# A transformer block on one core: GpSimd's norms add a negated mean, the residual's copy waits for the normed rows, a table load and a cast change place

### Which function is being tuned?

```python
# attention block, on _layernorm(x)
scores = jnp.einsum('bthd,bshd->bhts', q, k) * softmax_scale      # 16 heads of 16
attention = jax.nn.softmax(scores, axis=-2)
post = jnp.einsum('bhts,bshd->bthd', attention, v)
post = jax.nn.gelu(post, approximate=False)
post = post / math.sqrt(S)
attn_out = post.reshape(B, S, d) @ out_w.T + out_b
x = _layer_norm(src + attn_out, ln1_g, ln1_b)
ff = jax.nn.gelu(x @ lin1_w.T + lin1_b, approximate=False) @ lin2_w.T + lin2_b
return _layer_norm(x + ff, ln2_g, ln2_b)
# feed-forward block, on _layernorm(x): router over 8 experts, top 2, one shared expert
expert_out = jnp.matmul(jax.nn.gelu(jnp.matmul(xt, w1) + b1), w2) + b2
out = expert_out * jnp.sum(combine, axis=-1, keepdims=True)
# the whole
x = x + _L0_attn_ref(_layernorm(x, axis=-1), ...)
x = x + _L0_ffn_ref(_layernorm(x, axis=-1), ...)
```

### Which lines change?

Four things are changed. GpSimd's `norm` computes (x + (-mean)) * rstd instead of (x - mean) * rstd; a small GpSimd instruction negates the means of norms 0 and 3 first. GpSimd's copy of the residual into `ares` waits for VectorE's four normed chunks of y1 (`s_y1`) and no longer for the two residual additions (`s_r1`). ScalarE runs a small Exp on a constant ahead of the loop over the score tiles. The first projection's cast on ScalarE moves from place 2 to 4 of the loop, and its low part on VectorE from 4 to 6. One row of the broadcast `gains` moves to a small tensor of its own, `shift`, which leaves five rows.

```diff
@@ scalar
+                if cur:
+
+                    act.activation(warm[:], half_c[:], ACT.Exp)
                 for t in range(T + 6):
-                    if t == 2 and nxt:
+                    if t == 4 and nxt:
                         qk_hi(0)
@@ vector
-            dve.tensor_tensor(rows_raw[0:2, :], rows_raw[0:2, :], gains[0:2, 1, :], ALU.add).then_inc(s_scaled, 1)
+            dve.tensor_tensor(rows_raw[0:2, :], rows_raw[0:2, :], shift_raw, ALU.add).then_inc(s_scaled, 1)
...
                         find_max(t)
-                    if t == 4 and nxt:
+                    if t == 6 and nxt:
                         qk_lo(0)
@@ gpsimd, ln_rstd
                 pool.tensor_scalar(veps[:, n, at], mv[:, n, at, 1], EPS, None, ALU.add).then_inc(s_ve[n], 1)
+                if n in (0, 3):
+
+                    pool.tensor_scalar(negmean[:, n, at], mv[:, n, at, 0], -1.0, None, ALU.mult).then_inc(s_ng[n // 3], 1)
                 pool.wait_ge(s_ve[n], units * elem + pr + 1)
@@ gpsimd, norm
                     pool.wait_ge(s_rs[n], 2 * elem + c // 2 + 1)
                     carrier(pool)
-                pool.tensor_scalar(dst, src, mv[:, n, c, 0:1], rstd[:, n, c:c + 1], ALU.subtract,
+                    pool.wait_ge(s_ng[n // 3], elem + 1 if n == 0 else 2 * elem + c // 2 + 1)
+                    carrier(pool)
+                pool.tensor_scalar(dst, src, negmean[:, n, c:c + 1], rstd[:, n, c:c + 1], ALU.add,
                                    ALU.mult).then_inc(s_nm[n], 1)
@@ gpsimd, body
                     pool.wait_ge(s_nm[0], 4 * (i + 2))
-                    reached(pool, s_r1, 2 * (i + 1))
+                    reached(pool, s_y1, 4 * (i + 1))
                     carrier(pool)
-                    pool.tensor_tensor(ares[:], xa[:], gains[:, 4:5, :].to_broadcast([P, CH, D]),
+                    pool.tensor_tensor(ares[:], xa[:], gains[:, 3:4, :].to_broadcast([P, CH, D]),
                                        ALU.add).then_inc(s_acopy, 1)
```

More of the change, by code:

```diff
@@ L22, in reached, with build @@
         eng.wait_ge(sem, count)
-def build(nc, x, wqk, wv, wo, w1, w2, f1, f2, wr, bqk, bl1, bf1, rows, gb, ln1c, ident_in, masks_in, out):
+def build(nc, x, wqk, wv, wo, w1, w2, f1, f2, wr, bqk, bl1, bf1, rows, shift, gb, ln1c, ident_in, masks_in, out):
     B, S, D = x.shape
@@ L66, in build @@
         masks = sb("masks", [P, 3])
-        gains = sb("gains", [P, 6, D])
+        gains = sb("gains", [P, 5, D])
         ident = sb("ident", [P, P])
@@ L83, in build @@
         rows_raw = ares[:, 0, :]
+        shift_raw = ares[0:2, 1, :]
         rows_hi = xT[:, 0, 0, 0:D]
@@ L101, in build @@
         veps = sb("veps", [P, 4, CH])
+        negmean = sb("negmean", [P, 4, CH])
         rstd = sb("rstd", [P, 4, CH])
         half_c = sb("half_c", [P, 2])
+        warm = sb("warm", [P, 2])
         minus_c = sb("minus_c", [P, 4])
@@ L143, in build @@
         s_rs = [sem(f"ln{n}_rstd") for n in range(4)]
+        s_ng = [sem(f"ln{n}_mean_negated") for n in (0, 3)]
         s_nm = [sem(f"ln{n}_normed") for n in range(4)]
@@ L260, in build @@
         NW = len(early)
-        N_LOADS = NW + 8
+        N_LOADS = NW + 9
         def carrier(eng):
@@ L336, in _ @@
             sp.dma_start(rows_raw[0:4, :], rows).then_inc(s_w, 16)
+            sp.dma_start(shift_raw, shift).then_inc(s_w, 16)
             sp.dma_start(bl1_c[:], bl1).then_inc(s_w, 16)
@@ L339, in _ @@
             sp.dma_start(ln1_c[:], ln1c).then_inc(s_w, 16)
-            sp.dma_start(gains[:], gb.unsqueeze(0).to_broadcast([P, 6, D])).then_inc(s_w, 16)
+            sp.dma_start(gains[:], gb.unsqueeze(0).to_broadcast([P, 5, D])).then_inc(s_w, 16)
             for n in (0, 3, 4, 5, 6, 7, 1, 2):
@@ L1126, in body @@
                 if prv:
-                    affine(2, m, 0, z, 2, s_ga)
-                    affine(2, m, 1, z, 2, s_ga)
+                    affine(2, m, 0, z, 1, s_ga)
+                    affine(2, m, 1, z, 1, s_ga)
                     scale2(0)
@@ L1289, in shift_x @@
                     at = xr[:, 2 * pr:2 * pr + 2, :]
-                    pool.tensor_tensor(at, at, gains[:, 3:4, :].to_broadcast([P, 2, D]), ALU.add).then_inc(s_xs, 1)
+                    pool.tensor_tensor(at, at, gains[:, 2:3, :].to_broadcast([P, 2, D]), ALU.add).then_inc(s_xs, 1)
                 def shift_v(pr):
@@ L1301, in shift_v @@
                     pool.tensor_tensor(at, raw_v(i, pr).rearrange("p (c d) -> p c d", c=2),
-                                       gains[:, 5:6, :].to_broadcast([P, 2, D]), ALU.add).then_inc(s_v, 1)
+                                       gains[:, 4:5, :].to_broadcast([P, 2, D]), ALU.add).then_inc(s_v, 1)
                 if prv:
@@ L1385 @@
         "rows": np.stack([lin2_b, lin2_b, ffn_b2, ffn_b2]),
-        "gb": np.stack([arr(L0_attn_ln1_g), arr(L0_attn_ln1_b), arr(L0_attn_ln2_g), arr(L0_attn_ln2_b),
+        "shift": np.stack([arr(L0_attn_ln1_b), arr(L0_attn_ln1_b)]),
+        "gb": np.stack([arr(L0_attn_ln1_g), arr(L0_attn_ln2_g), arr(L0_attn_ln2_b),
                         arr(L0_attn_out_b), b_in[2 * d:]]),
```

### What does the profiler show before the change?

How to read it: one execution, slowest core, us unless ns; L and a number is a source line. 1 busy time by engine, 2 the same in 40 slices (tenths; PEclk the granted TensorE clock), 3 DMA queues, 4 the chain that set the end, 5 groups by cost and what they waited for, 6 DMA issues and landing times.

```text
span 3287.1 us, 69513 instructions
## 1 busy us (share of the span) xinstructions
PE 3152.9 (96%) x19616; PEld 2291.7 (70%) x19616; DVE 2474.0 (75%) x4979; ACT 2279.4 (69%) x5410; POOL 2120.0 (64%) x2523
## 2 busy tenths in 40 slices
PE   5779999999999999999999999999999999999998
PEld 3456677776677776677776677776677776677777
DVE  4668777778777778777778777788777787777773
ACT  3657776667776667776668776668766678766763
POOL 4766666666666666666666666666666666666553
PEclk8889999999999999999999999999999999999999
DMA  6333333233322233322333332333332333332300
GB/s 187 78 86 90 104 83 74 74 88 89 102 77 71 79 92 89 102 77 66 81 89 96 97 82 61 85 89 96 94 83 62 86 89 96 91 84 58 74 27 20
DMA packets 171249, 275.31 MB, mean 84 GB/s; under 512 B 13876, under 2 KB 63160, under 8 KB 171192
## 3 DMA queue, kind: packets, MB, share of 16 engines
q1 hardware_dynamic: 171192, 274.61, 32.0%
HBM read 173.89 MB, written 100.66 MB: 84 GB/s over the span
## 4 chain that ended last, share of the span: by engine, by line
PE 78%; issue 8%; DVE 7%; ACT 3%; POOL 2%; DMA 0%; DVEq 0%; ACTq 0%; SPq 0%; POOLq 0%
PE score L462 17%; PE score L508 15%; PE bl L473 14%; PE pv L524 14%; PE ql L462 7%; PE ql L452 4%; PE pv L462 3%; ACT E L788 2%; PE ql L581 2%; DVE negmax L965 1%; DVE y L1071 1%; DVE y L1081 1%; DVE mv L922 1%; PE ql L444 1%; DVE stats L915 1%
## 5 line engine op out<-in xcount | busy, mean ns | idle before, releaser
L965 DVE TENSOR_REDUCE negmax<-score 128x1 f32<-128x512 f32 x2048 | 1319.5, 685 | 338.4 <-PE score L508 333.3
L788 ACT ACTIVATE E<-score,negmax 128x512 f32<-128x512 f32 x2048 | 1384.8, 693 | 110.5 <-DVE negmax L965 98.8
L508 PE MATMUL score<-qst,kst 128*128 128x512 f32 x2048 | 784.9, 432 | 22.3 <-ACT E L788 14.7
L1268 POOL TENSOR_TENSOR rZ<-Z,minus_c 128x4 f32<-128x4 f32 x480 | 486.0, 1012 | 493.6 <-ACT E L788 492.6
L508 PEld LDWEIGHTS score<-qst,kst 128*128 128x128 f32 x2048 | 363.5, 188 | 478.5 <-ACT E L788 450.5
L524 PE MATMUL pv<-E,vpad 128*32 128x512 f32 x4096 | 547.1, 606 | 12.5 <-POOL vpad L1275 8.6
L473 PEld LDWEIGHTS bl<-W,hs 128*128 128x128 f32 x3072 | 434.6, 189 | 36.9 <-POOL hs L1249 6.1
L473 PE MATMUL bl<-W,hs 128*128 128x256 f32 x3072 | 448.6, 281 | 5.0 <-POOL hs L1249 5.0
L788 ACT ACTIVATION_READ_ACCUMULATOR E<-score,negmax 128x1 f32 x2048 | 429.8, 210 | 0.0
L462 PE MATMUL score<-xT,F 128*128 128x512 f32 x1536 | 378.4, 402 | 0.0
L462 PEld LDWEIGHTS score<-xT,F 128*128 128x128 f32 x1536 | 286.4, 190 | 115.5 <-issue 50.3
(11 more groups left out here) (138 smaller groups left out, 4678.6 us busy)
## 6 DMA issues: line engine op xcount, KB each, us to landing
qst<-q_scratch SPq DMA_DIRECT2D x256, 256.0 KB, 6.1
kst<-k_scratch SPq DMA_DIRECT2D x256, 256.0 KB, 4.1
k_scratch<-aT SPq DMA_DIRECT2D x192, 256.0 KB
q_scratch<-aT SPq DMA_DIRECT2D x128, 256.0 KB
xin<-in_x SPq DMA_DIRECT2D x32, 512.0 KB, 3.6
xr<-in_x SPq DMA_DIRECT2D x32, 512.0 KB, 3.5
out<-x SPq DMA_DIRECT2D x64, 256.0 KB, 2.2
g<-in_f SPq DMA_DIRECT2D x4, 512.0 KB, 7.4
```

The costliest lines, as they stand in the source:

```text
L508: pe.matmul(SB[j][:], kst[:, par, j, sc * P:(sc + 1) * P], qst[:, 4 * half + j, :], start=True, stop=True).then_inc(s_score, 1)
L788: act.activation(E[:, t % ES, :], SB[t % 4][:], ACT.Exp, bias=negmax[:, t:t + 1], accum_out=Z[:, t // 4, t % 4:t % 4 + 1]).then_inc(s_exp, 1)
L965: dve.tensor_reduce(negmax[:, t:t + 1], SB[t % 4][:], AX.X, ALU.max, negate=True).then_inc(s_max, 1)
L1268: pool.tensor_tensor(rZ[:, gr % 2, :], Z[:, gr, :], minus_c[:], ALU.pow).then_inc(s_rz, 1)
```

### How long did it take before?

| | |
|---|---|
| median of 3 runs | 3301.16 us (3300.56 to 3303.67) |
| profiled execution: time, span | 3289.54 us, 3287.1 us |
| TensorE matmul busy | 3152.9 us (96%) |
| VectorE busy | 2474.0 us (75%) |
| ScalarE busy | 2279.4 us (69%) |
| GpSimd busy | 2120.0 us (64%) |
| mean granted clock of TensorE | 0.987 |

### What was expected?

TensorE, busy for 96% of the span, was taken to bound the kernel, other engines costing time only where it runs out of work. The terms 26 + 4 + 6 = 36 us gave 3265 us; forecast 3266 us, range 3246 to 3288.

### What happened to the run time?

Faster: a run takes 1.5% less time than it did.

The changed kernel took 3251.48 us (median; 3249.50 to 3253.73) where the kernel before took 3301.78 us in the same comparison: a ratio of 0.9852, with a 95% interval of 0.984 to 0.9864, 50.3 us less. In a later comparison it took 3250.03 us against 3287.28 us, a ratio of 0.9889 (0.9873 to 0.9906), 37.3 us less. The changed kernel repeats within 2 us between the two; the kernel before doesn't, and its trace (3289.5 us) belongs with the later figures.

A forecast was written before the change was run, and what follows sets the result against it.

The forecast's parts named there:

- The largest term: Ahead of lin1: with the copy behind the normed rows, the norm pair needs 0.74 us again; 26 us gained.
- can't win more: At lin1: TensorE's gain is capped by its idle time, 31 turns x 0.89 us, 28 us, of which 26 counted.
- The norms' term: GpSimd's norms fall to about 0.3 us; TensorE waits for them only in filling and draining turns; 4 us gained.
- The start's term: At the turn's start, early exponential and later cast cut waits of 0.40 and 0.42 us; 0.2 us a turn, 6 us.
- the strongest way to a slower kernel: Cast two places on keeps its bank, delaying second projection 0.5 us a turn; lin1's idle time stays; 3312 us; slower 0.04.

### Why was the prediction right?

**The main cause of the outcome is the place of GpSimd's residual copy.** With that one wait changed and nothing else, the kernel fell from 3288.9 to 3253.1 us (ratio 0.9892, interval 0.9876 to 0.9909); the whole change, beside similar runs, from 3287.3 to 3250.0 us (0.9889). The copy of 2.39 us used to start just ahead of VectorE's second pair of norms. That pair then took 2.69 us instead of 0.74, because its first instruction could not end before the copy had. With the copy behind the norms every norm takes 0.41 us (mean 882 ns before, 411 after), and TensorE's wait for lin1's operand, 26.8 us in 30 turns, falls to 1.1 us.

**The largest term had the right mechanism and was sized too small.** I had said that TensorE can't win more than the 0.89 us for which it idled ahead of lin1, 28 us in 31 turns, of which I counted 26. That wait gave what was counted: 26.8 us before, 1.1 us after. But the copy alone gave 35.8 us, so "can't win more" is the step that failed. Three things were left out:

- TensorE also waited for the held norm itself, at the transposes of the second pair of chunks: 6.5 us in 8 places before (`PE pv L444 <- DVE y L1081: 6.5, 8, 2.6` in the list of its waits), 0.9 us after and 0.7 with the copy alone. Two of the eight, 2.3 and 2.6 us, belong to the first two elements, where the pipeline fills; the other six, 0.28 us each, stand in longer turns.
- Some turns of the kernel before are longer. In 6 of its 28 full turns (those ahead of the pipeline's draining) GpSimd's power for the second pair takes 1.33 us and not 0.73. Everything behind it comes 0.6 us later, the norm that the copy holds back is on the path, and the turn takes 0.61 us more (99.38 us against 98.77), 3.7 us in the six. In the kernel before:

```profile
1413.90 1.33 POOL L1202 TENSOR_TENSOR rstd<-veps,half_c 128x2 f32<-128x2 f32 x1
...
1415.21 2.39 POOL L1339 TENSOR_TENSOR ares<-xa,gains 128x1024 f32<-128x1024 f32 x1
...
1415.39 2.69 DVE L1081 TENSOR_SCALAR y<-y,mv,rstd 128x256 f32<-128x256 f32 x2 [0.72 <-POOL rstd L1202]
```

In the changed kernel the long power stands in 25 of the 28 full turns and costs nothing, as the pair behind it is short: a usual turn takes 97.8 us with it.

- A usual turn gained a little more than the idle time, 0.94 us (98.77 to 97.83), 26 us in 28 full turns. Counted from the turn's router matmul, lin1 started at 35.08 us and now starts at 33.88 us: 1.20 us earlier. It now starts 0.36 us after the start of transposes that are shown as 0.60 us long, so 0.24 us of overlap came on top of the idle time. Some 0.26 us is given back later, most of it in lin1's second half and at the start of the next turn.

The traces' 29 turns sum to 2862.6 us before, 2832.9 us after, and 2830.0 us with the copy alone. Of the last difference, 32.6 us, some 1.5 us are not the copy's: in a turn or two of every one of these three traces TensorE's granted clock falls to half for a few us and the turn takes 1.5 us more, and the kernel before has two such full turns where the copy alone has one.

**The norms' term (4 us) did not show.** I had forecast 0.3 us for a norm in GpSimd in place of 1.23. GpSimd's norm with an addition takes 0.56 us where it runs alone and 1.13 us on average beside VectorE's work (1.23 and 1.71 us with a subtraction). With the norms alone changed GpSimd lost 135 us of busy time and TensorE's waits for its first norms 3 us, yet the kernel took 3288.9 us, as before. What was right is that this engine's work is off the path: 135 us less of it moved the time by nothing that can be measured.

**The start's term (6 us) was wrong.** I had counted 0.2 us a turn for an exponential run early and a cast moved two places on. With these two alone the kernel took 3289.6 us beside 3288.9, and 0.2 us a turn lies outside the interval. The exponential did start 0.27 us earlier against the first score, and the sixth score's wait fell from 0.42 to 0.26 us. But the cast's low part, two places on, is what the second projection waits for, and its weights now wait 0.42 us. I had named this wait as the first half of the strongest way to a slower kernel; its second half, that lin1's idle time would stay, did not come.

**The size of the total** is right beside the later runs (36 us forecast, 37.3 measured), by terms that erred both ways: 26 against 35.8, 4 and 6 against nothing measurable. That the total came out so near is luck as far as these errors cancel. In the first comparison it was 50.3 us, since the kernel before took 3301.8 us there. Why it did is not settled. More of the turns with the long power would do it, 20 or so of 0.61 us, and the changed kernel would not notice them. The number of such turns does vary: 6 and 7 of 28 in two traces of the kernel before, 14 in that of the kernel whose norm walks in steps of two, which took 4.5 us more than the kernel before it stood beside. And the first comparison isn't alone: beside a kernel whose norm was cut into one and 255 columns, two of seven executions of the kernel before took 3300 us, another 3285. No trace of such an execution was taken.

**Why the norm waits for the copy.** The traces show four things: the held norm ends 0.15 us after the copy does, whether the copy takes 2.34 or 2.54 us, and not at a share of its speed; row statistics (two in 0.74 us) and a subtraction with one operand in PSUM (0.66 us) run under the copy at their usual pace; a norm of one column runs under it in 0.27 us; and one of 255 columns takes 2.29 us. The Trainium skill says, in SBUF — State Buffer, section SBUF: two separate sides, that VectorE and GpSimd share one pair of ports as an exclusive lock: a VectorE instruction in a two-port mode, or one with two SBUF inputs beside a GpSimd instruction that reads SBUF, can't run together with GpSimd's, and the one that starts first holds the pair to its end. The first two of the four agree with it, and so does the fourth by the condition named below; of one column that condition says nothing. One row isn't explained by it: in a usual turn of the kernel before, GpSimd's power (from 1513.27 us) and VectorE's subtraction with two SBUF operands (from 1513.35 us) run side by side in their usual 0.73 and 0.69 us. That the fast mode by itself is what shuts the norm out was argued and not isolated: a norm in steps of two and one of 255 columns were both meant to leave the mode, and neither got slower (413 and 406 ns). The Trainium skill, page VectorE: DVE Perf Modes, section What auto-detection actually checks, fits that: for a single source and a destination in SBUF it asks for outermost dimensions that are both even or equal, and speaks of a step of one for 16-bit tensors only.

### What carries over to other kernels?

Where two engines can't run together, look for a long instruction of the engine off the path that starts just ahead of a short one on the path: nearly its whole length is added to the short one, and moving one wait was worth 35.8 us here, while making GpSimd's own work 135 us cheaper was worth nothing. Size such a gain by every wait that goes back to the held instruction, also in the turns that are longer than the usual one and where the pipeline fills, and not by the one wait that returns each turn: that one held 26 us of the 36. When a cast is moved out of one engine's way, look at who needs its bank next: 0.16 us off one wait came back as 0.42 us in another.

### What did the runs show of the hardware?

- An instruction can take 0.73 or 1.33 us at the same place of the program: GpSimd's power of 128x2 starts 0.57 us after the start of VectorE's norm pair in usual and in long turns, and VectorE's subtraction with two SBUF operands (0.69 us) 0.08 us behind it. In the long ones the power ends 0.56 us after that subtraction, as if it had waited for it; in the others both run side by side. What decides is open.
- GpSimd's norm of 128x256 with two pointer scalars takes 1.23 us with a subtraction and 0.56 us with an addition.
- TensorE's granted clock falls from full (2.4 GHz) to half (1.2 GHz) for a few us in one or two full turns of most of these traces, each time just behind the router's matmuls, with TensorE busy up to the fall and through it, and the turn takes 1.5 us more. In the changed kernel (span, busy time of each engine, then granted clock, DMA share and GB/s):

```profile
1470.00:1471.00 1.00, 1.00 (x8) 0.00 (x0) 0.82 (x7) 0.78 (x2) 0.92 (x3) 0.50 0.00 0
```

- Cutting VectorE's four norms a turn into eight instructions cost 86 us; a usual turn took 102.4 us in place of 98.8, and 3.6 us is more than the 0.8 us that four more instructions, 0.19 us from one start to the next, would add. The page of that kernel shows what came with it: one instruction queue moves 158 packets in place of 28. In the kernel with the cut norm:

```profile
q14 instruction: 158, 1.29, 0.1%
```

In the kernel before:

```profile
q14 instruction: 28, 0.23, 0.0%
```

That is some 5 packets of 8 KB in each of the loop's 27 passes; from 590 to 2960 us of the trace, inside the loop, the kernel before moves none. The same trace shows where the time goes, in VectorE's waits:

```profile
DVE negmax L965 <- issue: 60.3, 26, 2.5
```

In 26 turns VectorE idles for 2.3 us ahead of its first maximum of the turn, with nothing to wait for that the profile shows; the kernel before has no such row. TensorE then waits for the scores (2.0 us at 1574.5 us of the trace), and behind that wait its granted clock falls to 0.50 in every one of these turns (here from 1576 to 1578 us). In the turn around 1570 us a packet of this queue starts at 1569.4 us, inside VectorE's idle stretch from 1569.0 to 1571.3. The stretch of score tiles from the first projection to that of the values takes 29.0 us there against 25.7 before. So VectorE stands still while its instructions are read again fits every row; no run took the reads away to show it.
